# Attention scores and weighted sums as plain float32 matmuls of two heads side by side

**Trace summary.** How to read it: one execution, slowest core, us unless ns; L and a number is a source line. 1 busy time by engine, 2 the same in 40 slices (tenths; PEclk the granted TensorE clock), 3 DMA queues, 4 the chain that set the end, 5 groups by cost and what they waited for, 6 DMA issues and landing times.

```text
span 137.7 us, 2570 instructions; the slowest of 8 cores (135.7 to 137.7 us)
## 1 busy us (share of the span) xinstructions
PE 126.2 (92%) x828; PEld 113.3 (82%) x828; DVE 98.2 (71%) x271; ACT 107.0 (78%) x275; POOL 88.6 (64%) x88
## 2 busy tenths in 40 slices
PE   5859997999999899999995989999999999999992
PEld 5749887887989799988985989887888888888881
DVE  5665997988999868867739779797577783434242
ACT  6755999999999999779699999999769996142000
POOL 7700039999443799879897644299699359997000
PEclk9999999999999999999999999999999999999999
DMA  5999940233700032964555300005447713630011
GB/s 104 146 315 307 281 146 0 79 86 148 204 31 0 0 77 82 288 169 152 162 174 165 118 0 5 0 0 161 158 149 183 255 42 126 162 143 5 0 40 38
DMA packets 5198, 16.18 MB, mean 118 GB/s; under 512 B 832, under 2 KB 1344, under 8 KB 5184
## 3 DMA queue, kind: packets, MB, share of 16 engines
q1 hardware_dynamic: 5040, 15.88, 38.6%
q10 hardware_dynamic: 144, 0.13, 0.3%
HBM read 15.74 MB, written 0.26 MB: 116 GB/s over the span
## 4 chain that ended last, share of the span: by engine, by line
PE 40%; ACT 34%; DMA 8%; issue 6%; DVE 5%; POOL 4%; SPq 0%; ACTq 0%
ACT prob L616 15%; PE ps L229 14%; PE ps L231 13%; PE ps L230 13%; DMA stage<-weights 8%; ACT slots_hi L414 5%; ACT oT_hi L326 5%; ACT pT_hi L329 4%; POOL slots_lo L433 4%; ACT kz_hi L326 3%; ACT v_hi L329 2%; PE ps L1116 1%; DVE slots_lo L433 1%; DVE pT_lo L351 1%; DVE ps L748 1%
## 5 line engine op out<-in xcount | busy, mean ns | idle before, releaser
L433 POOL TENSOR_TENSOR slots_lo<-stage,slots_hi 128x512 fp32r<-128x512 f32 x48 | 60.9, 1295 | 19.1 <-ACT slots_hi L414 19.1
L414 ACT ACTIVATE slots_hi<-stage 128x1024 fp32r<-128x1024 f32 (+1 forms) x29 | 28.7, 999 | 9.7 <-DMA stage<-weights 9.3
L440 POOL TENSOR_TENSOR prob<-prob,rsum 128x512 f32<-128x512 f32 x16 | 16.7, 1043 | 16.0 <-DVE rsum L763 16.0
L616 ACT ACTIVATE prob<-ps,nmin 128x128 f32<-128x128 f32 x64 | 22.7, 391 | 0.1
L874 DVE SCALAR_TENSOR_TENSOR xres<-ps,wse,xres 128x256 f32<-128x256 f32 x16 | 7.7, 484 | 12.6 <-PE ps L231 12.3
L229 PE MATMUL ps<-zT_lo,slots_hi 128*128 128x256 f32 x48 | 13.9, 289 | 3.1 <-DVE zT_lo L351 1.7
L346 DVE TENSOR_TENSOR oT_lo<-ps,oT_hi 64x256 fp32r<-64x256 f32 x32 | 13.5, 421 | 2.2 <-ACT oT_hi L326 1.6
L229 PE MATMUL ps<-slots_lo,q_hi 128*128 128x512 f32 (+1 forms) x40 | 14.9, 373 | 0.0
L616 ACT ACTIVATION_READ_ACCUMULATOR prob<-ps,nmin 128x1 f32 x64 | 14.9, 232 | 0.0
L231 PE MATMUL ps<-slots_hi,q_lo 128*128 128x512 f32 (+1 forms) x40 | 14.7, 368 | 0.0
L230 PE MATMUL ps<-slots_hi,q_hi 128*128 128x512 f32 (+1 forms) x40 | 14.7, 368 | 0.0
(11 more groups left out here) (123 smaller groups left out, 380.6 us busy)
## 6 DMA issues: line engine op xcount, KB each, us to landing
stage<-weights SPq DMA_DIRECT2D x27, 512.0 KB, 4.2
prob<-weights SPq DMA_DIRECT2D x2, 512.0 KB, 10.8
stage<-ctxT SPq DMA_DIRECT2D x1, 256.0 KB, 2.7
out<-xres SPq DMA_DIRECT2D x2, 128.0 KB, 2.1
xres<-x ACTq DMA_DIRECT2D x1, 128.0 KB, 3.3
xres<-x SPq DMA_DIRECT2D x1, 128.0 KB, 3.1
graw<-wgate SPq DMA_DIRECT2D x1, 10.0 KB, 3.4
gbias<-bgate SPq DMA_DIRECT2D x1, 5.0 KB, 3.5
```

The costliest lines, as they stand in the source:

```text
L414: i = nc.scalar.activation(dst, src, ACT.Copy)
L433: e.tensor_tensor(lo, src, hi.bitcast(F32), ALU.subtract).then_inc(w_lo[who], 1)
L440: e.tensor_tensor(pr, pr, rsum[:, s % 2, r].unsqueeze(2).broadcast_to([P, HP, P]), ALU.mult).then_inc(prob_done[who], 1)
L616: e = nc.scalar.activation(prob[:, s % 2, n, :], bank(f"S {s} {h}")[:, i * P:(i + 1) * P], ACT.Exp, bias=nmin[:, s % 2, n:n + 1], scale=-1 ...
```

**Old kernel.**

- unprofiled runs: 140.01, 149.74, 149.84 us
- the profiled execution: 139.37 us, its slowest core's span 137.7 us
- granted TensorE clock, all cores: 0.999 to 1.000
- busy in the span: PE 92%, ACT 78%, DVE 71%, POOL 64%
- DMA: 16.18 MB, mean 118 GB/s

**Reference program.**

```python
q, k, v = x @ Wq, x @ Wk, x @ Wv                   # per head 64 wide
scores = SCALE * einsum('bqhd,bkhd->bhqk', q, k) (+ causal penalty)
out = einsum('bhqk,bkhd->bqhd', softmax(scores), v) @ Wr
x = x + attn(layernorm(x), Wq, Wk, Wv, Wr)         # layer 0
x = x + xattn(layernorm(x), ctx, w_q, w_k, w_v, w_o)   # layer 1
x = x + swiglu(flat @ w_in.T) @ w_out.T + sum_e (h * w_se[:, e]) @ w2[e].T
```

**Modification.** The matmuls of scores and weighted sums become plain float32 matmuls of one head each, with the two heads of a pair issued one after the other on different halves of the array: scores take 64 rows of q and k each, weighted sums write 64 rows of the output each. q, k, v and p are therefore copied out of PSUM once, by ScalarE or VectorE, and not split; `kz` with its zeroing is gone; the weighted sum of a step fills one bank, `oT` is split whole. 13 slots and 4 staging buffers replace 12 and 3. Some high parts of weights move from ScalarE to GpSimd and VectorE, 9 of 16 sums of the softmax from ScalarE's accumulator to a VectorE reduction, and 6 of 16 normalisations from GpSimd to VectorE. The feed-forward part gets buffers of its own, and the order on all engines is new.

```diff
-STAGES = 3
+STAGES = 4
-SLOTS = 12
+SLOTS = 13
...
-             "dve": [],
-             "pool": []}
+             "dve": ["w2 2u"],
+             "pool": ["wq l/0", "wq l/1", "wq u", "wk u", "w2 0l", "wout", "w2 0u", "w2 1u"]}
...
-NORMS_DVE = []
-SUMS_DVE = []
+NORMS_DVE = ["1 0", "2 0", "3 1", "4 0", "4 1", "7 1"]
+SUMS_DVE = ["0 0", "1 0", "2 1", "3 0", "3 1", "5 1", "4 1", "6 1", "6 0"]
...
-        q = pair_sb("q", [P, PAIRS, GT])
-        kz = pair_sb("kz", [P, PAIRS, 2, GT])
-        v = pair_sb("v", [P, T, INNER])
+        q, k = sb("q", [P, PAIRS, GT]), sb("k", [P, PAIRS, GT])
+        v = sb("v", [P, T, INNER])
-        pT = pair_sb("pT", [P, NB, P])
-        oT = pair_sb("oT", [P, HP, P])
+        pT = sb("pT", [P, 2, 2, HP, P])
+        oT = pair_sb("oT", [P, 2, HP, P])
...
+        def copies(eng, who, *names):
+            for name in names:
+                dst, src, scale = copy_target(name)
+                wait_mm(eng, name)
+                if who == "act":
+                    i = nc.scalar.activation(dst, src, ACT.Copy, scale=scale)
+                elif scale == 1.0:
+                    i = nc.vector.tensor_copy(dst, src)
+                else:
+                    i = nc.vector.tensor_scalar(dst, src, scale, None, ALU.mult)
+                i.then_inc(unit_free[who], 1)
...
-            def scores(s, c):
+            def scores(s):
-                for j in range(2):
-                    i = g * HP + 2 * c + j
-                    mm = product(bank(f"S {s} {c}")[:, j * 2 * P:(j + 1) * 2 * P], [t[:, i, tok(b)] for t in q],
-                                 [t[:, i, :, tok(b)] for t in kz], True, True, skip_group_check=True)
-                mm.then_inc(s_mm, 1)
+                for i in range(HP):
+                    for h in range(2):
+                        mm = nc.tensor.matmul(bank(f"S {s} {h}")[:, i * P:(i + 1) * P], q[head_rows[h], g * HP + i, tok(b)],
+                                              k[head_rows[h], g * HP + i, tok(b)], start=True, stop=True)
+                        if i == HP - 1:
+                            mm.then_inc(s_mm, 1)
...
-            def weighted_values(s, c):
+            def weighted_values(s):
-                    mm = product(bank(name)[:, j * 2 * P:(j + 1) * 2 * P], [t[:, b, col] for t in v],
-                                 [t[:, 2 * i:2 * i + 2, :] for t in pT], True, True, skip_group_check=True)
+                for i in range(HP):
+                    for h in range(2):
+                        head = 2 * (g * HP + i) + h
+                        mm = nc.tensor.matmul(bank(f"o {s}")[head_rows[h], i * P:(i + 1) * P],
+                                              v[:, b, head * HD:(head + 1) * HD], pT[:, s % 2, h, i, :],
+                                              start=True, stop=True)
                 mm.then_inc(unit_mm, 1)
```

More of the change, by code:

```diff
@@ new lines @@
+HI_DVE = ["o 1", "o 6"]
+FREED_ACT = ["q 0 1", "k 0 0", "k 0 1", "v 0 0 0", "v 0 1 1", "p 0 1", "p 0 0", "p 1 1", "p 2 0", "k 1 0",
+             "p 2 1", "k 1 1", "v 1 0 0", "v 1 0 1", "q 1 2", "q 1 3", "q 1 0", "v 1 1 0", "p 5 1", "p 4 0",
+             "p 6 0", "p 7 1", "p 7 0"]
+FREED_DVE = ["z 0 0", "z 0 1", "q 0 0", "q 0 2", "k 0 3", "q 0 3", "k 0 2", "v 0 0 1", "v 0 1 0", "o 0", "p 1 0",
[4 rows of a table added]
+MINIMA = ["0 0", "0 1", "1 0", "1 1", "2 0", "2 1", "3 0", "3 1", "5 1", "5 0", "4 0", "4 1", "6 1", "6 0",
@@ L118 @@
 RESIDUALS = ["0 0", "0 1", "1 0", "1 1"]
-SILUS = ["0 0", "0 1", "1 0", "1 1"]
+SILUS = ["0 0", "0 1", "1 1", "1 0"]
 GATES = [0, 1]
@@ L133 @@
 USERS |= {"wout": [f"s {b}" for b in range(T)]}
-PROJECTS = {f"{n} {h}": [f"{4 * 'wx'.index(n[0]) + 2 * b + i} {c}" for b in range(T) for c in range(2)]
+PROJECTS = {f"{n} {h}": [4 * 'wx'.index(n[0]) + 2 * b + i for b in range(T)]
             for n in ("wr", "xr") for i, h in enumerate("lu")}
@@ L202, in build @@
         g_hi, g_lo = sem("g_hi"), sem("g_lo")
-        unit_mm, unit_free = sem("unit_mm"), sem("unit_free")
+        unit_mm = sem("unit_mm")
+        unit_free = {e: sem(f"unit_free_{e}") for e in ("act", "dve")}
         unit_hi = {e: sem(f"unit_hi_{e}") for e in ("act", "dve")}
@@ L245, in wait_scores, with wait_projected, wait_hi @@
             eng.wait_ge(s_mm, SCORES.index(f"{s} {c}") + 1)
[L247 to L256, removed]
+        def wait_projected(eng, s):
+            eng.wait_ge(proj_mm, PROJECTED.index(s) + 1)
+        def wait_hi(eng, name):
+            who = "act" if name in HI_ACT else "dve"
+            eng.wait_ge(unit_hi[who], (HI_ACT if who == "act" else HI_DVE).index(name) + 1)
         def wait_normalised(eng, s, c):
@@ L285, in wait_bank, with copy_target @@
                 wait_unit(pe, before[-1])
+        def copy_target(name):
+            kind, *a = name.split()
+            a = [int(i) for i in a]
+            src = bank(name)
+            if kind in "qk":
+                return ((q if kind == "q" else k)[:, 2 * a[1]:2 * a[1] + 2, :], src.rearrange("p (i t) -> p i t", i=2),
+                        -SCALE if kind == "q" else 1.0)
+            if kind == "v":
+                return v[:, a[1], a[2] * HC:(a[2] + 1) * HC], src, 1.0
+            assert kind == "p"
+            return flat(pT[:, a[0] % 2, a[1], :, :]), src, 1.0
         def unit_target(name):
@@ new lines, in unit_target @@
+            if kind == "o":
+                return [flat(t[:, a[0] % 2, :, :]) for t in oT], src
+            assert kind == "h"
+            return [t[:, a[1] * HT:(a[1] + 1) * HT, tok(a[0])] for t in hid], src.rearrange("p (m t) -> p m t", m=HT)
+        def copies(eng, who, *names):
[9 more added lines that the diff above has]
+                i.then_inc(unit_free[who], 1)
@@ L318, in hi_parts @@
         def hi_parts(act, *names):
             for name in names:
+                (hi, _), src = unit_target(name)
                 wait_mm(act, name)
-                if name[0] in BY_HEAD:
-                    if name.startswith("k 0"):
-                        act.wait_ge(k_zero, len(ZERO_ACT + ZERO_DVE + ZERO_POOL))
-                    for h in range(2):
-                        (hi, _), src = head_target(name, h)
-                        nc.scalar.activation(hi, src, ACT.Copy).then_inc(unit_hi["act"], 1)
-                else:
-                    (hi, _), src, scale = unit_target(name)
-                    nc.scalar.activation(hi, src, ACT.Copy, scale=scale).then_inc(unit_hi["act"], 1)
+                nc.scalar.activation(hi, src, ACT.Copy).then_inc(unit_hi["act"], 1)
@@ L356, in before_in_stage @@
+                (hi, lo), src = unit_target(name)
+                wait_hi(dve, name)
+                nc.vector.tensor_tensor(lo, src, hi.bitcast(F32), ALU.subtract).then_inc(unit_free["dve"], 1)
         def before_in_stage(name):
@@ L455, in store @@
             def store(b):
-                sp.wait_ge(unit_free, max(FREED.index(n) for n in FREED if n[0] in "se" and n.split()[1] == str(b)) + 1)
+                sp.wait_ge(unit_free["dve"], max(FREED_DVE.index(n) for n in FREED_DVE if n[0] in "se" and n.split()[1] == str(b)) + 1)
                 sp.dma_start(out[b], xres[:, b, :]).then_inc(stored, 16)
@@ L503, in _ @@
             nc.gpsimd.memset(mhalf[:], -0.5).then_inc(zeroed, 1)
-            for i in ZERO_POOL:
-                nc.gpsimd.memset(zero_part(i).bitcast(F32), 0.0).then_inc(k_zero, 1)
-            pool.wait_ge(zeroed, 3)
+            pool.wait_ge(zeroed, 2)
             def masks():
@@ L600, in _ @@
             act.preload_act_table(ACT.Exp)
-            act.wait_ge(zeroed, 1)
-            for i in ZERO_ACT:
-                part = zero_part(i)
-                nc.scalar.activation(part, zero[:].unsqueeze(2).unsqueeze(3).broadcast_to(part.shape),
-                                     ACT.Copy).then_inc(k_zero, 1)
             def exps(s, h):
@@ L667, in _ @@
-            hi_parts(act, "o 0 1", "p 1 0")
-            exps(2, 1)
-            hi_parts(act, "p 1 1")
-            exps(3, 0)
-            hi_parts(act, "o 1 0", "o 1 1", "p 2 0", "p 2 1")
-            exps(3, 1)
-            piece_hi(act, "act", "xk l")
-            hi_parts(act, "o 2 0", "o 2 1", "p 3 1", "p 3 0")
+            hi_parts(act, "z 0 0", "z 0 1")
+            piece_hi(act, "act", "wk l/0", "wk l/1")
+            copies(act, "act", "q 0 1", "k 0 0", "k 0 1")
+            piece_hi(act, "act", "wv l", "wv u", "wr l", "wr u")
@@ L675, in _ @@
+            piece_hi(act, "act", "ctx")
+            exps(0, 1)
+            exps(0, 0)
+            piece_hi(act, "act", "xk l")
+            copies(act, "act", "v 0 0 0", "v 0 1 1")
+            exps(1, 0)
+            copies(act, "act", "p 0 1")
+            exps(1, 1)
+            copies(act, "act", "p 0 0")
+            piece_hi(act, "act", "xk u")
+            hi_parts(act, "o 0")
+            exps(2, 0)
+            exps(2, 1)
+            copies(act, "act", "p 1 1")
             piece_hi(act, "act", "xv l")
@@ L676, in _ @@
             gate_hi()
```

(317 more changed lines are left out.)

273 lines of the change are left out of this document (83 added, 190 removed), and 59 rows, old and new, of tables (BANK, FREED, FREED_DVE, HI_ACT).

**Forecast.** The prediction took TensorE to bound the kernel, busy for 126.2 of 137.7 us. From 140 us it took 7 for overlapping matmuls and 3 for smaller gaps, and added 1 for the start: 131 us, range 126 to 141 us.

**Effect.** Slower: a run takes 6.4% more time than it did.

| | before | after |
|---|---|---|
| executions of the first series | 139.75, 140.01, 149.74, 149.84 us | 148.05, 148.38, 148.51, 148.74 us |
| median | 144.88 us | 148.44 us |
| ratio as measured | | 1.064, 95% interval 1.0588 to 1.0692: slower |
| core at full clock (medians of cores) | 136.6 us | 130.6 us |
| core at the lowered clock | 147.4 us (later series) | 146.0 us |

The changed kernel ran twice more in that series, in 148.79 and 148.92 us, and in each of its six executions two or more cores stood at a mean granted clock of 0.83. The ratio of 1.064 comes out as that of 148.74 and 148.92 us, where cores of both dies stood so, to 139.75 and 140.01 us; the medians of all four give 148.44 against 139.88 us for these two, or 1.061. At equal clock the order is the other way round.

What follows compares the result with a forecast made beforehand.

Steps and rivals of the forecast that it cites:

- the clock: The prediction has no term for it; its sum starts from 140 us.
- The chance of 0.09 for slower: Whole kernel: chance of slower by over 2% 0.09, beside 0.75 for faster by over 2% and 0.16 within 2%.
- the way to slower that was named: Attention on TensorE: halves do not overlap, switching forms drains the array, TensorE gains 5 us and more; kernel takes 143 us.
- Side by side matmuls overlap, counted as 7 us gained: Scores and weighted sums: 23.0 us become 14.1 if two heads run at once, 28.2 if not; incomplete overlap counted, 7 us gained.
- ScalarE from 107 to about 70 us: ScalarE loses nine accumulator reads, most oT copy time, half of other evictions and kz zeroing; falls from 107 to about 70 us.
- smaller gaps of TensorE: Between attention matmuls: ScalarE's share of the chain shows as some 8 us of TensorE gaps, 3 us of them gained.
- The start later by 1 us: Kernel start: GpSimd's first high parts may delay it by 1 us.
- The sum of 131 us: Whole kernel: 140 - 7 - 3 + 1 = 131 us, from matmul overlap, smaller gaps and later start.

Runs made afterwards that it cites:

- the execution of 133.43 us: The changed kernel run again without edit on the first chip of the experiments; the one execution of six with no lowered core, the others 148.05 to 148.60 us.

**Why the prediction was wrong.**

**Main cause of the measured outcome.** In 22 of the 26 executions of the changed kernel at least one pair of neighbouring cores lost its full clock (such an execution, and such a core, is called lowered here), and the slowest core sets the time. A core at 1.00 takes 130 us, a core that falls to 0.81 at about 14 us takes 146; the engine with 84% of that core's chain of waits is TensorE. The kernel before had such cores in 9 of 49 executions and ends at 139 us in most. So 148.4 us stands against 139.9 us, 6% slower, though every core at full clock is 6 us faster than it was: without lowered cores the changed kernel takes 133.1 to 134.8 us (four executions) against 138.4 to 141.1 us (ratio on one chip 0.9586, 0.9494 to 0.9677), and with lowered cores in both, 148.4 against 149.5 us by median.

**The step that failed** is a term that the prediction put at nothing without a reason, the clock: it started its sum from 140.01 us and from a trace with all clocks at 0.999 to 1.000 and took that clock to stay. The two times of before near 149.8 us, in the table beside it, were left out of the sum as something that comes to any kernel alike. The counts show that it does not: the share of lowered executions belongs to the kernel. The chance of 0.09 for slower was far too small, and the way to slower that was named (halves that do not overlap) is not what happened.

**Side by side matmuls overlap, counted as 7 us gained: right.** The prediction doubted whether two heads on different halves of the array run at the same time, and took it as likelier. The records of the scores start 0.058 us apart and those of the weighted sums 0.054; with the four matmuls of one half of the array issued before the four of the other (the halves in turn) it was 0.095 and 0.087 us and the kernel took 139.2 us, that of before. From 192 x 0.12 = 23.0 us before to 128 x 0.058 + 128 x 0.054 = 14.3 us are 8.7 us of TensorE; busy time of a core at full clock fell from 126 to 119 us. The Trainium skill, page "TensorEngine Tiling (Array Packing)", section "Key Properties", says that different tiles can execute weight loads and matmuls in parallel. The traces agree, since only the order of issue was changed between 0.095 and 0.058 us. The overlap is not complete, as was allowed for: the pair costs about 0.6 of the two in turn, not 0.5. That the weight loads are the reason is not shown.

**ScalarE from 107 to about 70 us: right in size (72.3 us), wrong in worth.** Three microseconds were counted for smaller gaps of TensorE, and they did not come. With the halves in turn TensorE is busy 127 us where it was 126, everything else is relieved, and the kernel takes the same time as before: ratio 1.001; the gaps of a core, its span less TensorE's busy time, shrank by about 1 us, from 10.5 to 9.4. With the heads in pairs they are 11 us again. One place that grew is 60 to 80 us, where TensorE is busy 16.9 us of 20 against 18.8 before and waits for GpSimd's normalisations and ScalarE's exponentials. ScalarE's 34% of the chain of waits was a share that others took over in part: in the execution of 133.43 us GpSimd has 13% of it and VectorE 10%.

**The start later by 1 us: not seen.** The first product came at 8.4 to 9.8 us, against 8.4 to 10.1 us before. The sum of 131 us was 2 to 4 us under the 133.1 to 134.8 us without lowered cores: the missing 3 us of gaps account for most of it, and in three of the four executions the slowest core had also had a stretch at half clock, which costs about 2 us; the fourth took 133.08 us.

**What stays open.** Which part of the change raises the share of lowered executions. From 10 to 14 us, just ahead of the fall, TensorE and the DMA do the same in both kernels (19 matmul records in each 2 us and a DMA share near 1.0 on most cores); what differs there is the work of ScalarE, VectorE and GpSimd, and most of it is put back with the old start. Putting back the old start, that is the zeroings and the high parts of the first q and k weights on ScalarE in place of GpSimd (7 of 12 lowered over two chips), its high parts alone (6 of 8), holding the early loads back (10 of 11) and issuing the halves in turn (10 of 22) leave it at more than that of before. The counts of pairs suggest that pairing contributes (22 of 56 pairs with pairing, 13 of 88 in turn, on the same two chips), yet the fall comes at 13 to 15 us in all but one of the pairs that were profiled, ahead of the first paired matmul of that execution, and no run shows how a later part could act on it. It was not tried to combine the variants, or to put idle time into TensorE's first 15 us.

**What to carry to other kernels.**

Where a time is that of the slowest of eight cores and the runs of before already fall into two groups ten microseconds apart, list the granted clock of every core in every execution first, forecast both levels and the share of each, and only then the work. A kernel bound by TensorE alone pays more for a lowered clock: 16 us here, and 17 us with the halves in turn, which has the full-clock time of before, against 11 us of before, when ScalarE shared the chain. So an optimisation that makes TensorE the only bound can win on every core and lose the metric. Two plain float32 matmuls on different halves of the array, issued alternately, cost about 0.6 of the same two issued half by half; the order of issue is what earns it.

**What the runs showed of the hardware that was not expected.**

The granted clock falls by pairs of neighbouring cores, from 1.00 to 0.81, at 13 to 15 us in seven profiled pairs and at about 82 us in one, and did not come back in any profile. A pair of another execution, with a mean clock of 0.923 and 137 us, looks like a second late fall; it has no trace. A pair's neighbours on the same die can keep 1.00. At the lowered clock a step of paired scores took 1.36 us in place of 1.16, and fp32r matmuls of 512 columns started 0.262 us apart in place of 0.228: 1.17 and 1.15 times as long for a clock that is 1.23 times slower (1 / 0.81). Single cores stood at half clock for some 3 us after TensorE had waited, as told above for 69.0 to 72.3 us, and were about 2 us later for it. The share of executions in which a pair falls to 0.81 depends on the kernel: none of 17 and five of six for two kernels run in turns on one chip.
